# Another order of the software-pipelined steps in the two layer passes

### Which function is being tuned?

```python
x = layernorm(x + attention0(x))            # 8 x 1024 x 256, 16 heads of 16
for l in range(2):                          # two layers, own weights each
    h = shift_token(x)                      # second half of the features, one token back
    q, k, v = split(h @ wqkv[l])            # 8 heads of 64
    q = l2norm(q) * q_scale[l]; k = l2norm(k) * k_scale[l]
    q, k = rotary_xpos(q, k)
    o = local_attention(q * 8, k, v)        # window 128, looks one window back
    y = x + o @ wo[l]
    h = layernorm(shift_token(y)) * ln_g[l] + ln_b[l]
    a, g = split(h @ w1[l] + b1[l])
    x = y + (a * gelu(g)) @ w2[l] + b2[l]
out = layernorm(x1 + x)                     # x1: the input of the two layers
```

### What was edited?

Only the order in which `plan_layer` lists its steps within a stage changes; the instructions and their operands stay, and the semaphore waits follow from the list. Of the order the diff shows, these are the moves: the third part of the exponentials, `exp` 2, goes from between the two MLP parts to ahead of the first of them and ahead of `p_transpose` 0; `exp` 1 goes ahead of `p_transpose` 3; `h_transpose` goes from ahead of `p_transpose` 0 to behind `p_transpose` 1; `ln_transpose` goes from ahead of `attend` 0 to behind `window_scores` 1; `y_stats` goes to behind the second MLP part; `y_shift`, `p_transpose` 2 and some `finish` and `finish_mean` steps are listed elsewhere, in part at the end of a stage instead of the start of the next.

```diff
--- before.py
+++ after.py
@@ -590,82 +590,82 @@
 
     for s in range(-2, TILES + 14):
         phase = s % MGRP
-        add("p_transpose", s - 3, 2)
         add("ln_apply", s - 5)
-        if phase == 0:
-            add("finish_mean", s - 9)
         add("window_scores", s - 2, 0)
         add("squares", s - 1)
         add("spread", s - 3)
-        add("ln_transpose", s - 5)
-        add("bias", s - 8)
-        if phase == 1 and last:
-            add("load_x1", s - 7)
         add("exp", s - 2, 0)
-        add("y_shift", s - 4)
+        add("exp", s - 2, 1)
+        add("attend", s - 3, 0)
         if phase == 3:
             add("mlp_out", s - 11)
-        add("attend", s - 3, 0)
+        add("p_transpose", s - 3, 3)
         add("rope_sin", s - 1)
-        add("p_transpose", s - 3, 3)
-        add("exp", s - 2, 1)
-        if phase == 1:
-            add("finish", s - 13)
         add("window_scores", s - 2, 1)
+        if phase == 3:
+            add("finish_mean", s - 11)
+        add("ln_transpose", s - 5)
+        add("load", s + 2)
+        add("bias", s - 8)
         add("project_v", s - 2)
         add("attend", s - 3, 1)
+        if phase == 0:
+            add("finish", s - 11)
+        add("exp", s - 2, 2)
+        add("p_transpose", s - 2, 0)
         add("o_split", s - 3)
-        if phase == 3 and last:
-            add("load_x1", s - 10)
         add("rope_cos", s - 1)
         add("o_rest", s - 3)
-        add("h_transpose", s)
+        if phase == 1 and last:
+            add("load_x1", s - 9)
         if phase == 0:
+            add("mlp_in", s - 8, 0)
+        if phase == 1:
             add("finish", s - 10)
-        add("y_stats", s - 4)
-        add("p_transpose", s - 2, 0)
         if phase == 3:
-            add("finish_mean", s - 11)
+            add("mlp_out", s - 10)
         if phase == 2:
             add("mlp_in", s - 10, 4)
-        if phase == 0:
-            add("mlp_in", s - 8, 0)
-        if phase == 3:
-            add("mlp_out", s - 10)
-        if phase == 3 and last:
-            add("load_x1", s - 8)
-        if phase == 1:
-            add("mlp_in", s - 9, 2)
-        if phase == 0:
-            add("finish", s - 11)
-        add("p_transpose", s - 2, 1)
-        if phase == 3:
-            add("mlp_out", s - 9)
-        add("exp", s - 2, 2)
-        if phase == 1 and last:
-            add("load_x1", s - 9)
         if phase == 3:
             add("finish_mean", s - 10)
         if phase == 3:
-            add("finish_mean", s - 9)
+            add("mlp_out", s - 9)
+        if phase == 1:
+            add("mlp_in", s - 9, 2)
+        add("p_transpose", s - 2, 1)
+        add("h_transpose", s)
+        if phase == 3:
+            add("mlp_out", s - 8)
         add("wo", s - 3)
+        if phase == 3 and last:
+            add("load_x1", s - 10)
+        if phase == 1:
+            add("mlp_in", s - 9, 3)
         if phase == 2:
             add("mlp_in", s - 10, 5)
-        if phase == 3:
-            add("mlp_out", s - 8)
         if phase == 0:
             add("mlp_in", s - 8, 1)
-        if phase == 1:
-            add("mlp_in", s - 9, 3)
-        if phase == 0:
-            add("finish", s - 9)
+        add("y_stats", s - 4)
         add("turn_q", s - 1)
         add("exp", s - 2, 3)
+        if phase == 3 and last:
+            add("load_x1", s - 8)
         add("project_k", s)
         add("turn_k", s - 1)
+        add("project_q", s)
+        if phase == 0 and last:
+            add("load_x1", s - 6)
+        if phase == 0:
+            add("finish", s - 12)
+        add("p_transpose", s - 2, 2)
+        if phase == 3:
+            add("finish_mean", s - 8)
+        if phase == 0:
+            add("finish", s - 10)
+        if phase == 3:
+            add("finish_mean", s - 9)
         add("invert", s - 2)
-        add("load", s + 2)
-        add("project_q", s)
+        add("y_shift", s - 3)
     return steps
```

### What did one profiled run look like?

One profiled execution on the slowest core, in us unless ns is written; L12 is line 12 of the kernel. 1 busy time (PEld: TensorE's weight loads), 2 busy tenths in 40 slices (PEclk: granted clock), 3 DMA queues, 4 the chain that ended last, 5 costly groups with the idle time before them and its releaser, 6 DMA issues. The chain is left out here.

```text
span 4676.0 us, 90461 instructions
## 1 busy us (share of the span) xinstructions
PE 4280.4 (92%) x28864; PEld 2612.1 (56%) x28864; DVE 3515.2 (75%) x8105; ACT 3304.1 (71%) x7177; POOL 2206.3 (47%) x3211
## 2 busy tenths in 40 slices
PE   6999999999999994899999999995799999999997
PEld 2323223232323222677777777774577777777776
DVE  4898888989898963676767767663577777777775
ACT  1787777877777882777777777773577777777774
POOL 5545545454545412544545444440554555555452
PEclk7999999999999996999999999997999999999999
DMA  1000000000000002000000000002000000000000
GB/s 32 19 2 22 15 17 15 17 13 20 20 10 13 17 11 65 13 14 20 14 19 15 16 18 17 19 11 67 11 20 23 20 26 21 27 23 19 27 19 26
DMA packets 112624, 95.03 MB, mean 20 GB/s; under 512 B 20312, under 2 KB 109996, under 8 KB 112172
## 3 DMA queue, kind: packets, MB, share of 16 engines
q1 hardware_dynamic: 102668, 86.08, 6.2%
q10 hardware_dynamic: 9504, 3.16, 0.3%
HBM read 55.13 MB, written 25.17 MB: 17 GB/s over the span
## 5 line engine op out<-in xcount | busy, mean ns | idle before, releaser
L397 ACT ACTIVATE a_probs<-a_psum 128x512 f32<-128x512 f32 x2048 | 1130.7, 605 | 351.5 <-PE a_psum L350 348.4
L426 DVE TENSOR_REDUCE a_row_max<-a_psum 128x1 f32<-128x512 f32 x2048 | 1304.6, 682 | 94.6 <-PE a_psum L334 80.4
L334 PE MATMUL a_psum<-a_stacks 48*128 48x512 f16 x2048 | 683.1, 388 | 8.5 <-DVE a_row_max L426 7.1
L350 PE MATMUL a_psum<-a_stacks 50*128 50x512 f16 x2048 | 650.8, 382 | 17.7 <-ACT a_probs L397 14.9
L1203 POOL TENSOR_SCALAR l_clipped<-l_squares_sum 128x16 f32<-128x16 f32 x128 | 34.9, 273 | 1076.0 <-DVE l_squares_sum L1080 1076.0
L357 PE MATMUL a_psum<-a_probs,a_v_ones 128*17 128x512 f32 x4096 | 539.0, 598 | 0.0
L1104 DVE CUSTOM_DVE_ANT_0 l_probs<-l_psum,l_mask 128x256 f32<-128x256 f32 (+1 forms) x1024 | 355.3, 403 | 222.4 <-PE l_psum L930 222.4
L350 PEld LDWEIGHTS a_psum<-a_stacks 50*128 50x128 f16 x2048 | 151.6, 93 | 644.4 <-issue 543.7
L1034 ACT ACTIVATE l_probs<-l_probs,l_neg_max 128x256 f32<-128x256 f32 (+1 forms) x1024 | 500.5, 495 | 1.4 <-DVE l_neg_max L1104 0.3
L1214 POOL TENSOR_TENSOR l_work_a<-l_work_a,l_work_b 128x512 f32<-128x512 f32 x256 | 380.0, 1484 | 217.8 <-DVE l_work_a L1094 217.0
L1027 ACT COPY l_probs_t<-l_psum 128x512 f32<-128x512 f32 (+1 forms) x512 | 285.9, 558 | 237.9 <-PE l_psum L939 237.7
(11 more groups left out here) (148 smaller groups left out, 10063.3 us busy)
## 6 DMA issues: line engine op xcount, KB each, us to landing
l_x<-x_scratch SPq DMA_DIRECT2D x128, 128.0 KB, 4.5
a_x_in<-x SPq DMA_DIRECT2D x8, 1024.0 KB, 5.4
a_x_res<-x SPq DMA_DIRECT2D x8, 1024.0 KB, 5.4
x_scratch<-a_x_out SPq DMA_DIRECT2D x64, 128.0 KB, 1.8
x_scratch<-l_x_out SPq DMA_DIRECT2D x64, 128.0 KB, 4.5
l_x_in<-x_scratch SPq DMA_DIRECT2D x64, 128.0 KB, 4.1
out<-l_x_out SPq DMA_DIRECT2D x64, 128.0 KB, 1.7
l_normed<-l_y SPq DMA_DIRECT2D x128, 63.5 KB
```

The source lines that it names most:

```text
L334: pe.matmul(max_banks[s.n % 3], stacks[rows, s.slot, 0, pair, s.t * P:(s.t + 1) * P], stacks[rows, s.slot, 1, pair, s.part * HALF:(s.part ...
L350: pe.matmul(score_banks[s.n % 3], k_rows, q, start=True, stop=True).then_inc(scores_ready, 1)
L397: act.activation(probs[:, s.n % (2 * GRP)], score_banks[s.n % 3], ACT.Exp, scale=float(INV_SCALE)).then_inc(probs_ready, 1)
L426: dve.tensor_reduce(row_max[:, s.part, s.j, s.t:s.t + 1], max_banks[s.n % 3], AX.X, ALU.max, negate=True)\
```

### How fast was the old version?

| | before |
|---|---|
| time, median of 3 | 4674.16 us (4670.36 to 4679.84) |
| profiled execution, its own time | 4677.77 us |
| its span | 4676.0 us |
| TensorE busy, all of it | 4280.4 us (92%) |
| VectorE, ScalarE, GpSimd busy | 3515.2, 3304.1, 2206.3 us |
| stretch of 800 us in the second layer pass: TensorE busy | 765.90 us |
| the same stretch: VectorE, ScalarE, GpSimd busy | 620.52, 595.96, 417.36 us |
| the same stretch: granted TensorE clock | 1.00 |

### What was expected?

TensorE was taken to set the pace in the layer passes, waiting for ScalarE's copy of q: 4674 - 103 = 4571 us, plus 10 us allowed, gives 4580 us, 8 times in 10 between 4562 and 4612 us.

### What happened to the run time?

New time over old: 0.9731, so faster.

| | before | new order |
|---|---|---|
| time, median of 4 | 4672.26 us (4669.27 to 4679.84) | 4547.20 us (4544.12 to 4551.60) |
| ratio | | 0.9731, 95% interval 0.9714 to 0.9748 |
| span of the profiled execution | 4676.0 us | 4549.8 us |
| TensorE busy, 28864 matmuls in both | 4280.4 us | 4252.5 us |
| 3700 to 4500 us: TensorE, ScalarE busy | 765.90, 595.96 us | 789.63, 552.13 us |

The change took away 125 us, where 94 us were forecast. The gain lies in the two layer passes: from the start of their first matmul to the start of their last they take 2842.9 us in the trace of before and 2711.7 us in the new one, 131 us less. The span shrank by only 126 us because the attention pass, the same code in both, ended 4.0 us later in the new trace; over the traces of this case it took between 1819.0 and 1830.9 us. The granted TensorE clock in the stretch is 1.00 in both.

The account below looks back on a forecast made before the run.

Parts of the forecast that it names:

- What bounds the kernel: In the layer passes TensorE sets the pace; nearly all its other time is the turn of k awaiting ScalarE's copy of q.
- Loads and exponentials both on the way to the copy: Between the two Gelus on ScalarE: two table loads of 1.28 us each and 1.13 us of exponentials delay the copy of q.
- The wait taken as 103 us: At the turn of k, TensorE's wait for the copy of q should vanish: 4674 - 103 = 4571 us.
- Nothing more comes from TensorE than its waits: On TensorE the matmuls stay the same, so no gain was expected beyond the vanished waits.
- 10 us added for new waits, filling and draining: Allowance of 10 us for short new waits and for fill and drain of each pass, giving 4580 us.
- The other moves, taken for neutral or harmful: Transpose of x later, MLP work still ahead of the projection of k; statistics of y nearer their normalisation, within the 10 us.
- The new waits that were feared: Short waits near the second `attend`, from the later transpose of x and at y's normalisation, within the 10 us allowed.
- The way to the other side: Copy ahead of the second `attend` 1 us late in 128 stages: 128 us lost, about 4700 us; chance of slower 0.03.

### Why the prediction fell short: the way was right, two sizes were not

The kernel came out 125 us faster (4672.3 to 4547.2 us, ratio 0.9731), and the main cause is the place of one step, the third part of the exponentials. It stood between two Gelus, so ScalarE loaded two tables more in each stage with MLP parts and was late with its copy of the turned q, for which TensorE, the engine that sets the pace, stood still. In the old order with this step alone moved ahead of both Gelus, the kernel took 4590.0 us where before took 4681.4 us; in the new order with this step alone put back, it took 4671.9 us.

- **What bounds the kernel: right.** TensorE's largest wait in the layer passes was the turn of k for the copy of q, 102.6 us by the profile's idle column; it is 1.9 us now. The next two, for the loads of x at the head of the passes (83.1 us) and for GpSimd's rotation (30.5 us), hardly moved.
- **Loads and exponentials both on the way to the copy: right, and each is needed.** With the loads kept and only the exponentials away the kernel took 4584.9 us. With the loads away and the exponentials directly ahead of the copy it took 4621.0 us. In the new order ScalarE idles 2.10 us ahead of the second Gelu, so most of the work ahead of that point hides, and work behind it does not: two loads and a small instruction, 2.8 us in each of 96 stages, cost only 32 us there.
- **The wait taken as 103 us: the size was wrong.** The column counts from the recorded end of the last matmul (0.40 us behind its start), but without a wait the next matmul starts after 0.23 us. From start to start the wait was 117.1 us before and is 5.7 us now: 111 us, and some 5 us more because behind a late first matmul of the turn the second is slower to follow. That is about 116 us for the term for which 103 stood. A run shows the difference alone: with the third part of the exponentials put back into the new order, TensorE's instructions the same in the same sequence, the 112 full stages (those that neither fill nor drain a pass) took 110.3 us more, where the idle column grew by 93.4 us and the waits from start to start by 104.8 us, with about 5 us for the second matmuls of late turns. The Trainium skill, Perfetto Trace Analysis, section Identifying the Most-Contended Engine, says of busy time, not of waits, that it is no good measure of how close TensorE is to the roofline, because its instructions are pipelined. This trace agrees as far as it can: busy time fell by 27.9 us for the same 28864 matmuls.
- **"Nothing more comes from TensorE than its waits", and 10 us added for new waits, filling and draining: wrong in sign.** From their first matmul to their last the layer passes took 2842.9 us in the trace of before and 2711.7 us in the new one. Beyond the 116 us that is another 15 us gained, where a loss of 10 us was added. Of these, 11 us lie in filling and draining, which went from 482.6 to 471.6 us. These too hang on the early place of the exponentials: 484.8 us with that step alone put back, 472.8 us with it alone moved in the old order. The other 4 us lie in the full stages, and no run took them apart.
- **The other moves, taken for neutral or harmful:** they are what makes the early exponentials cheap. Moved alone these left the layer passes 40 us longer than the whole change does, and cost two new waits, 14 us for the copy ahead of a turn of the probabilities and 14.5 us ahead of the second MLP part. With two of the other moves beside them, a piece of `mlp_out` put ahead of that turn and the transpose of x put between the MLP parts, both waits were gone: 4553.5 us with the three moves, beside 4547.9 us for the whole change and 4679.0 us for before. Which of the two moves took which wait away was not tested apart, nor what gives the 17 us by which the layer passes of the whole change are still shorter in the traces. The new waits that were feared stayed small.
- **The way to the other side,** 1 us lost ahead of the second `attend` in each stage: in the new kernel's 800 us stretch TensorE waited there once, for 0.5 us.

With the wait put at 116 us and no allowance the forecast would have been 4674 - 116 = 4558 us; even that is 11 us too high, by about what filling and draining gave.

### What carries over to other kernels?

A table load belongs to the order of functions: look for an activation of one table between two of another, and for what waits behind it. Take the loss of a wait on TensorE from start to start against an interval without a wait, not from the idle column; here the column hid 0.17 us each time, which was nearly half of a short wait (0.21 us shown, 0.38 us lost). Look at the filling and draining of a pipeline as well as at its full stages; here they held 11 of 131 us. And when work is moved earlier on an in-order engine, ask what now stands behind it: the moves that look idle beside the main one may be what pays for that.

### What did the runs show of the chip?

A table load on ScalarE took 1.283 us in every case. In the MLP stages the next activation started 0.01 to 0.02 us behind it: a load at 4007.55 for 1.28 us, the exponentials at 4008.85. The Trainium skill, ScalarE: Activation LUTs, section What ACT_TABLE_LOAD costs, gives the same 1283 ns but adds a drain of about 1380 ns to every switch. In this trace the copy ahead of the load ended at 4007.54, so neither side of the load shows a drain, and the measurement decides: 1.28 us for a load. What a switch costs besides is the overlap of two neighbouring activations, about 0.10 us here (a Gelu at 4006.39 for 0.67 us, the copy behind it at 4006.96). A load need not wait for the data of the activation that it serves: with the two loads kept, the one for the second Gelu started at 3915.80, before the matmul that filled the Gelu's bank (3916.00 for 0.40 us) had ended. On TensorE, at a granted clock of 1.00, a matmul of 512 columns followed the one before it after 0.23 us, and one of 128 columns after 0.11 us; behind a late turn of k the second matmul of the turn took 0.16 us to follow the first, in before and in the three runs that kept such stalls (the third part of the exponentials put back, put behind the second MLP part, and the two loads kept).
